# Box filter with its column sums in one fp32 tile instead of a pair of fp16 tiles

### What does this kernel compute?

```python
def _box_filter(x, r):          # r = 8, so k = 17
    C = x.shape[1]
    k = 2 * r + 1
    dn = ('NCHW', 'HWIO', 'NCHW')
    wx = jnp.full((1, k, 1, C), 1.0 / k, dtype=x.dtype)
    x = lax.conv_general_dilated(x, wx, window_strides=(1, 1), padding=[(0, 0), (r, r)], dimension_numbers=dn, feature_group_count=C)
    wy = jnp.full((k, 1, 1, C), 1.0 / k, dtype=x.dtype)
    x = lax.conv_general_dilated(x, wy, window_strides=(1, 1), padding=[(r, r), (0, 0)], dimension_numbers=dn, feature_group_count=C)
    return x

...
x = x + _L0_conv_ref(_gn(x), L0_conv_weight, L0_conv_bias)
x = x + _L1_conv_ref(_gn(x), L1_conv_coeff_real, L1_conv_coeff_imag, L1_conv_proj)
x = x + _L2_conv_ref(_gn(x))
x = x + _L3_conv_ref(_gn(x))
```

### What does the change do?

The column sums are copied from PSUM to SBUF once, in fp32, by ScalarE. VectorE no longer makes a low part. The second box pass multiplies fp32 sums by an fp32 band: four matmuls of 136 columns for a channel in fp32 where there were eight in fp16. Two fp32 copies of the band are written by VectorE once, before the loop. The first box pass now waits for ScalarE's read of its PSUM bank, no longer for VectorE's. `conv_mem` columns 2048 to 4096 hold the fp32 sums in four buffers, where the fp16 parts had been.

```diff
@@ -160,6 +160,7 @@
         energies = sb("energies", [P, 16])
         pcol = [sb(f"pcol{n}", [P, 4]) for n in range(2)]
         picked = sb("picked", [P, 2, G])
+        bands = sb("bands", [P, REACH])
         work = sb("work", [P, 9216])
 
         raw = [a[:, CB * KP * e:CB * KP * (e + 1)].rearrange("p (w k) -> p w k", w=CB)
@@ -205,7 +206,9 @@
             return [mem[:, at + 256 * e:at + 256 * (e + 1)].bitcast(F16).rearrange("p (a w) -> p a w", a=2) for e in range(4)]
 
         xhi, xlo = f16parts(conv_mem, 0), f16parts(conv_mem, 1024)
-        thi, tlo = f16parts(conv_mem, 2048), f16parts(conv_mem, 3072)
+        sums_t = [conv_mem[:, 2048 + 512 * e:2560 + 512 * e].rearrange("p (a w) -> p a w", a=2) for e in range(4)]
+
+        band = [bands[:, :], c("fh")[:, 0:REACH]]
 
         uws = [a.rearrange("p (c r n) -> p c r n", c=4, r=2) for a in (work[:, 5120:6144], conv_mem[:, 0:1024])]
         L1 = [work[:, 6144 + 512 * e:6656 + 512 * e].rearrange("p (c n) -> p c n", c=4) for e in range(3)]
@@ -229,7 +232,7 @@
                  "xb_clear xb_pool xb_dve mix_done y_act y_dve turned t_copied col_done u_ready "
                  "px_done px_read energy_done mean_ready groups_ready groups_done var_ready root_ready scales_ready "
                  "spec_done spec_added mean_read summed "
-                 "xhi_ready xlo_ready box1_done thi_ready tlo_ready box2_done box_added box_counted "
+                 "band_ready xhi_ready xlo_ready box1_done t_read box2_done box_added box_counted "
                  "u_started u_summed uw_ready rows1_done l1_ready l1_placed low2_done l2_ready l2_placed low3_done l3_placed wave_added right_added left_added")
         S = {n: sem(n) for n in names.split()}
         raw_in = [sem(f"raw_in{e}") for e in range(4)]
@@ -528,7 +531,7 @@
                 pe.wait_ge(S["xhi_ready"], n + 1)
                 pe.wait_ge(S["xlo_ready"], n + 1)
                 if n >= 2:
-                    pe.wait_ge(S["tlo_ready"], n - 1)
+                    pe.wait_ge(S["t_read"], n - 1)
                 for wh in range(2):
                     for r in range(2):
                         for x in (xhi, xlo):
@@ -537,17 +540,16 @@
                 last.then_inc(S["box1_done"], 1)
 
             def box2(n):
-                pe.wait_ge(S["thi_ready"], n + 1)
-                pe.wait_ge(S["tlo_ready"], n + 1)
+                if n == 0:
+                    pe.wait_ge(S["band_ready"], 1)
+                pe.wait_ge(S["t_read"], n + 1)
                 if n:
                     pe.wait_ge(S["box_added"], n)
                 for r in range(2):
                     for wh in range(2):
                         lo_, hi_ = ((0, REACH), (W - REACH, W))[wh]
-                        for t in (thi, tlo):
-                            last = mm(ps[:, 4, 256 * r + lo_:256 * r + hi_], t[n % 4][:, wh, 128 * r:128 * r + 128],
-                                      bw[:, wh, lo_:hi_], start=wh == 0 and t is thi, stop=wh == 1 and t is tlo,
-                                      skip_group_check=True)
+                        last = mm(ps[:, 4, 256 * r + lo_:256 * r + hi_], sums_t[n % 4][:, wh, 128 * r:128 * r + 128],
+                                  band[wh], start=wh == 0, stop=wh == 1, skip_group_check=True)
                 last.then_inc(S["box2_done"], 1)
 
             def rows1(m, half):
@@ -725,11 +727,11 @@
                 act.activation(xhi[n % 4].rearrange("p r w -> p (r w)"), X[1 - n // C % 2][:, n % C, :, :].rearrange("p r w -> p (r w)"),
                                ACT.Copy).then_inc(S["xhi_ready"], 1)
 
-            def sums_high(n):
+            def sums_out(n):
                 act.wait_ge(S["box1_done"], n + 1)
                 if n >= 4:
                     act.wait_ge(S["box2_done"], n - 3)
-                act.activation(thi[n % 4].rearrange("p h s -> p (h s)"), ps[:, 2 + n % 2, :], ACT.Copy).then_inc(S["thi_ready"], 1)
+                act.activation(sums_t[n % 4].rearrange("p h s -> p (h s)"), ps[:, 2 + n % 2, :], ACT.Copy).then_inc(S["t_read"], 1)
 
             def square(n):
                 act.wait_ge(S["box_added"], n + 1)
@@ -790,7 +792,7 @@
                 if 5 <= n < C * B + 5:
                     square(n - 5)
                 if 2 <= n < C * B + 2:
-                    sums_high(n - 2)
+                    sums_out(n - 2)
                 if n < C * B:
                     high(n)
                 k = image_of_stats(n, 8)
@@ -1125,6 +1127,9 @@
             dve.wait_ge(S["scales_ready"], 1)
 
 
+            v.tensor_copy(band[0], bw[:, 0, 0:REACH])
+            v.tensor_copy(band[1], bw[:, 1, W - REACH:W]).then_inc(S["band_ready"], 1)
+
             def image(n):
                 return X[1 - n // C % 2][:, n % C, :, :].rearrange("p r w -> p (r w)")
 
@@ -1137,11 +1142,6 @@
                     dve.wait_ge(x_in[1 - k % 2][ch // 4], x1_count(k))
                 dve.wait_ge(S["spec_done"], n + 1)
                 v.scalar_tensor_tensor(image(n), image(n), factor(0, n), ps[:, n % 2, :], ALU.mult, ALU.add).then_inc(S["spec_added"], 1)
-
-            def sums_low(n):
-                dve.wait_ge(S["thi_ready"], n + 1)
-                v.tensor_tensor(tlo[n % 4].rearrange("p h s -> p (h s)"), ps[:, 2 + n % 2, :], thi[n % 4].rearrange("p h s -> p (h s)"),
-                                ALU.subtract).then_inc(S["tlo_ready"], 1)
 
             def box_add(n):
                 dve.wait_ge(S["box2_done"], n + 1)
@@ -1239,8 +1239,6 @@
                         stage(m)
                 if n < C * B:
                     spec_add(n)
-                if 2 <= n < C * B + 2:
-                    sums_low(n - 2)
                 k = image_of_stats(n, 5)
                 if k is not None:
                     stats_reduce(k)
```

### Where does the old version spend its time?

One profiled execution on the slowest core, in us unless ns is written; L12 is line 12 of the kernel. 1 busy time (PEld: TensorE's weight loads), 2 busy tenths in 40 slices (PEclk: granted clock), 3 DMA queues, 4 the chain that ended last, 5 costly groups with the idle time before them and its releaser, 6 DMA issues. The chain is left out here.

```text
span 1154.1 us, 28531 instructions
## 1 busy us (share of the span) xinstructions
PE 1043.7 (90%) x11572; PEld 945.4 (82%) x11572; DVE 948.1 (82%) x2134; ACT 620.7 (54%) x1263; POOL 316.8 (27%) x212
## 2 busy tenths in 40 slices
PE   0699999999999999999896999899989999899675
PEld 0699999999999989999885888787768777787553
DVE  7488858878687858975777688999999999999985
ACT  5323362325423452213544677677876777777665
POOL 0244014420344024321030444333322323232000
PEclk9999999999999999999999999999998999999999
DMA  9664088516863297400004200003443344441244
GB/s 385 248 250 152 1 346 314 213 41 253 312 231 119 93 370 256 155 1 1 1 2 188 104 1 2 1 1 111 147 147 95 138 139 143 147 147 74 109 183 183
DMA packets 27454, 167.43 MB, mean 145 GB/s; under 512 B 3168, under 2 KB 3296, under 8 KB 11872
## 3 DMA queue, kind: packets, MB, share of 16 engines
q1 hardware_dynamic: 23904, 141.04, 33.5%
q10 hardware_dynamic: 3456, 25.17, 5.3%
HBM read 107.47 MB, written 58.72 MB: 144 GB/s over the span
## 5 line engine op out<-in xcount | busy, mean ns | idle before, releaser
L379 PE MATMUL ps<-Whi,conv_mem 128*128 128x128 f16 x2048 | 345.2, 220 | 9.0 <-DVE conv_mem L936 6.7
L380 PE MATMUL ps<-Wlo,conv_mem 128*128 128x128 f16 x2048 | 345.1, 220 | 0.0
L381 PE MATMUL ps<-Whi,conv_mem 128*128 128x128 f16 x2048 | 345.1, 220 | 0.0
L834 POOL TENSOR_TENSOR conv_mem<-x,conv_mem 128x512 f16<-128x512 f32 x128 | 148.4, 1160 | 312.5 <-ACT conv_mem L725 312.4
L379 PEld LDWEIGHTS ps<-Whi,conv_mem 128*128 128x128 f16 x2048 | 201.2, 98 | 9.6 <-DVE conv_mem L936 6.8
L381 PEld LDWEIGHTS ps<-Whi,conv_mem 128*128 128x128 f16 x2048 | 201.2, 98 | 0.0
L380 PEld LDWEIGHTS ps<-Wlo,conv_mem 128*128 128x128 f16 x2048 | 201.2, 98 | 0.0
L523 PE MATMUL ps<-cst,work 128*128 128x256 f32 x512 | 138.7, 395 | 0.0
L814 POOL TENSOR_TENSOR conv_mem<-conv_mem 128x1161 f16<-128x1161 f32 x31 | 71.9, 2320 | 235.6 <-ACT conv_mem L637 197.2
L535 PE MATMUL ps<-boxm,conv_mem 128*128 128x256 f16 x1024 | 134.3, 275 | 0.0
L953 DVE SCALAR_TENSOR_TENSOR x<-ps,small,x 128x1024 f32<-128x1024 f32 x64 | 82.2, 1284 | 57.0 <-PE ps L381 56.8
(11 more groups left out here) (214 smaller groups left out, 1948.8 us busy)
## 6 DMA issues: line engine op xcount, KB each, us to landing
x<-x_pairs SPq DMA_DIRECT2D x32, 1024.0 KB, 6.6
out<-x SPq DMA_DIRECT2D x32, 1024.0 KB, 4.8
x_dram<-x ACTq DMA_DIRECT2D x24, 1024.0 KB, 7.7
x<-x_dram SPq DMA_DIRECT2D x24, 1024.0 KB, 6.4
conv_mem<-x_blocks SPq DMA_DIRECT2D x32, 580.5 KB, 3.8
work<-x_blocks SPq DMA_DIRECT2D x32, 580.5 KB, 3.8
x<-coeff SPq DMA_DIRECT2D x8, 1024.0 KB, 7.4
cst<-const SPq DMA_DIRECT2D x1, 1282.0 KB, 22.0
```

What stands on the lines that cost most here:

```text
L379: mm(o, xh, Whi[:, d, :], start=d == 0, stop=False)
L380: mm(o, xh, Wlo[:, d, :], start=False, stop=False)
L381: last = mm(o, xl, Whi[:, d, :], start=False, stop=d == 3)
L834: gp.tensor_tensor(xlo[n % 4].rearrange("p r w -> p (r w)"), X[1 - n // C % 2][:, n % C, :, :].rearrange("p r w -> p (r w)"), xhi[n % 4].r ...
```

### What were the times without the change?

| what | value |
|---|---|
| time, median of 3 runs | 1153.28 us (1153.12 to 1155.81) |
| time of the profiled execution | 1155.95 us |
| its span | 1154.1 us |
| TensorE busy | 1043.7 us (90%) |
| VectorE busy | 948.1 us (82%) |
| ScalarE busy | 620.7 us (54%) |
| GpSimd busy | 316.8 us (27%) |
| second box pass on TensorE (L548) | 1024 matmul passes, first at 643.4 us, last at 1077.9 us |
| low part of the sums on VectorE (L1143) | 128 instructions, 684 ns each, 87.5 us |
| high part of the sums on ScalarE (L732) | 593 ns each between 800 and 1000 us |

### What happened to the run time?

Slower: a run takes 1.4% more time than it did.

| | before | after |
|---|---|---|
| time, median of 3 runs | 1153.28 us | 1169.75 us |
| ratio (95% interval) | | 1.0136 (1.0113 to 1.0159) |
| time of the profiled execution, its span | 1155.95, 1154.1 us | 1170.24, 1168.4 us |
| TensorE busy | 1043.7 us | 1076.0 us |
| VectorE busy | 948.1 us | 871.6 us |

The kernel became 16.5 us (1.4%) slower, which is clear of the noise. The profiled execution of before lies 2.7 us above its median and that of after 0.5 us above, so the two traces differ by 14.3 us only.

The account below looks back on a forecast made before the run. TensorE was taken to bound the kernel up to step 41, then VectorE, with TensorE taking over after the change; +18.5 us and +11 to +15 us, band copy under 1 us, made +32 us: 1185 us, range 1174 to 1195.

Parts of the forecast that it names:

- TensorE alone is the limit until the pyramid joins: Up to step 41: TensorE is busy for all 20 of 20 us, 2.44 us a channel.
- An fp32 call of 136 columns is two passes at 0.12 us, +0.45 us a channel: Second box pass: four fp32 calls make eight passes, 0.98 us a channel; +18.5 us over 41 channels of the first regime.
- TensorE takes over from VectorE in the pyramid groups: Groups of four channels, pyramid in loop: TensorE needs 15.5 us, VectorE about 12.3; +11 to +15 us on 22 groups.
- The waits at the image ends stay as they are: Image ends, where statistics go around three engines: waits stay about as they are.
- The part behind the last box pass stays as it is: Behind 1078 us: the time stays about as it is.

### Why the direction was right and the size wrong

The main cause of the measured outcome: the second box pass in fp32 holds TensorE for 0.93 us a channel instead of 0.53 us, and TensorE is either already the limit (before the wavelet pyramid of the next layer joins the loop) or becomes it. With the fp32 passes and VectorE's instruction both kept, the kernel took 1175.7 us against 1153.6 us before; with VectorE's instruction taken out and the fp16 passes kept, it took 1121.7 us. The latter leaves the low part of the sums out. The change pays the first and can collect only a small part of the second:

| | VectorE makes the low part | VectorE does not |
|---|---|---|
| second pass in 8 fp16 passes | 1153.6 us | 1121.7 us |
| second pass in fp32 | 1175.7 us | 1169.8 us |

VectorE's relief is worth 31.9 us beside fp16 passes and 5.9 us beside fp32 passes. The fp32 passes cost 22.1 us where VectorE keeps its instruction and 48.1 us where it doesn't.

The forecast was 1185 us (1174 to 1195). The measured 1169.75 us is on the forecast side, 1.4% above before, and below the range. The forecast rise was 32 us; of the 15.5 us that did not come, about 4.4 belong to the first stage, about 4.7 to the pyramid groups and about 6 to the image ends (where an image of 32 channels is finished and its statistics are turned into scales). Step by step:

- **TensorE alone is the limit until the pyramid joins: right.** The first 32 channels took 2.48 us each before (2.44 had been read) and 2.88 us with the change, and with VectorE's instruction alone taken out exactly what they took before.
- **An fp32 call of 136 columns is two passes at 0.12 us, +0.45 us a channel: right in kind, too large.** Eight passes took 0.93 us, 0.116 each. Against 0.53 us that is +0.40 us. The 0.12 had been scaled from passes with a slow first pair, and eight times 0.12 is 0.96 us, not the 0.98 us of the forecast. Up to step 41 of the loop the forecast was 41 times 0.45, 18.5 us, and 14.1 us came: the box additions are four steps behind, so only 37 channels had passed, and 37 times 0.40 is 14.8 us. The Trainium skill, FP8 and Floating Point Precision, section TensorE Precision Notes, counts true fp32 as four passes through the array. The traces agree in sum: a call of 136 columns takes 0.93 / 4 = 0.232 us as two records, and eight fp16 passes of 136 columns took 0.47 us at the shortest, 0.059 us each, a quarter.
- **TensorE takes over from VectorE in the pyramid groups: right, with the growth too large.** The forecast set 15.5 us a group against 15.0, and +0.5 to +0.7 us. It is 15.28 against 14.92 us (two groups: 30.57 and 29.85). That is +0.36 us a group, some 8 us on 22 groups, where 11 to 15 had been forecast.
- **The waits at the image ends stay as they are: wrong, and the step that failed.** An image end cost before 5.1 and 3.9 us over two regular groups (34.98 and 33.72 against 29.85 us), and 1.2 us each with the change (31.79 against 30.57). The reason given, that statistics go around three engines, does not account for them: they were for the most part VectorE's own work. At the second end twelve small instructions of VectorE took 2.96 us and four more 1.35 us (849.90 to 851.25 us), 4.3 us together, and they counted because VectorE was the limit: with the box addition put ahead of the twelve in the kernel before, and the clock full, an image end still cost 2.6 us over two groups (32.45 against 29.85 us). Once it has slack, they run mostly beside TensorE, which waited 3.35 us there before and 0.76 us with the change. With VectorE's instruction put back into the changed kernel the ends took 6.0 us more in the trace and the kernel 5.9 us more in its median, while the regular groups did not move. So it is VectorE's relief that pays back here, and not TensorE's slower pace: with fp32 passes and VectorE's instruction kept, the kernel was 22.1 us slower than before, and the first stage and the groups alone make 14.1 + 8.3 = 22.4 us. Those 1175.7 us lie inside the forecast range; what took the changed kernel out of it is the pay-back at the image ends, which the forecast had put at nothing.
- **The part behind the last box pass stays as it is: right.** It took 75.5 us and 75.7 us.

Of the traces' 14.5 us over the loop, the first part gives +14.1, the groups about +8.3 and the image ends about -7.9, as the remainder. In the medians, which differ by 16.5 us, the pay-back is about 6 us, since the profiled execution of before was one of its slower ones.

The half clock behind the pauses was a small part in the medians. The trace of before shows a lower clock at each of three image ends (0.50 of full in the lowest 2 us at each), behind pauses of TensorE of 3.3 to 3.6 us; with the box addition of the channel put ahead of the twelve small instructions in the kernel before, the clock stayed full and the kernel gained 1.7 us (ratio 0.9984, 0.9975 to 0.9994). How those 1.7 us divide between the clock and the shorter pauses stays open. In the traces the same edit took 5.1 us off the loop, 2.4 us of them because the profiled execution of before lay that much above its median.

### What carries over to other kernels?

Before an operation is traded from one engine to another, compute the work of each engine for one period in every stage, by the distances between starts: the trade was 0.40 us of TensorE against 0.68 us of VectorE a channel, and it loses because the engine that pays had only 14.92 - 13.75 = 1.2 us of slack in a group of four channels (1.6 us were added) and none at all in the first stage (13.75 us is a group with VectorE's instruction taken out and the fp16 passes kept). When a limit changes hands, look also at the rare stretches: serial small instructions at an image end cost their full time only on the engine that is the limit. Here the worthwhile half was the relief of VectorE; taken alone, without the low part, it was worth 31.9 us, and that is the room a cheaper way to carry precision would have.

### What did the runs show of the hardware?

The fp32 matmul records follow their columns here: those of 124, 128 and 136 columns start 0.11 to 0.12 us apart and those of 256 columns about 0.22 us apart.

VectorE and GpSimd, each reading two operands in SBUF, waited for each other. VectorE's addition of 1016 columns (L1200) took 1.20 to 1.22 us wherever no subtraction of GpSimd (L834 in the kernel before) was running when it began. Where one was, the addition ended 1.06 to 1.09 us after GpSimd's end, in each of the 17 to 19 cases of each of the five traces. It goes the other way round too. The rows are from the kernel before, and then two pairs from the run with VectorE's relief alone; in the last pair VectorE was first:

```profile
771.79 1.16 POOL L834 TENSOR_TENSOR conv_mem<-x,conv_mem 128x512 f16<-128x512 f32 x1 [2.48 <-ACT conv_mem L725]
772.24 1.78 DVE L1200 TENSOR_TENSOR work<-work,x 128x1016 f32<-128x1016 f32 x1
...
780.64 1.15 POOL L834 TENSOR_TENSOR conv_mem<-x,conv_mem 128x512 f16<-128x512 f32 x1 [0.80 <-ACT conv_mem L725]
780.83 2.04 DVE L1200 TENSOR_TENSOR work<-work,x 128x1016 f32<-128x1016 f32 x1
...
766.95 1.21 DVE L1200 TENSOR_TENSOR work<-work,x 128x1016 f32<-128x1016 f32 x1
767.00 2.18 POOL L834 TENSOR_TENSOR conv_mem<-x,conv_mem 128x512 f16<-128x512 f32 x1 [2.48 <-ACT conv_mem L725]
```

GpSimd's first instruction ends at 771.79 + 1.16 = 772.95 us and VectorE's at 774.02 us, 1.07 us later; in the last pair GpSimd ends 1.02 us behind VectorE's end at 768.16 us and takes 2.18 us instead of 1.16. So an instruction's mean length depends on what the other engine happens to be doing. With the relief alone, between 760 and 960 us, the two had these means:

```profile
L834 POOL TENSOR_TENSOR conv_mem<-x,conv_mem 128x512 f16<-128x512 f32 x58 | 89.7, 1547 | 112.7 <-ACT conv_mem L725 112.7
...
L1200 DVE TENSOR_TENSOR work<-work,x 128x1016 f32<-128x1016 f32 x14 | 26.9, 1920 | 0.0
```

and in the changed kernel, between 800 and 1000 us, these:

```profile
L836 POOL TENSOR_TENSOR conv_mem<-x,conv_mem 128x512 f16<-128x512 f32 x52 | 63.0, 1212 | 137.1 <-ACT conv_mem L727 137.1
...
L1200 DVE TENSOR_TENSOR work<-work,x 128x1016 f32<-128x1016 f32 x13 | 17.9, 1376 | 0.0
```

The Trainium skill, SBUF — State Buffer, section SBUF: two separate sides, says that VectorE and GpSimd share a pair of ports that one of them locks for a whole instruction, among others where VectorE has two SBUF inputs against a GpSimd instruction that reads SBUF. The traces agree, with the 1.06 to 1.09 us above. In the kernel before, VectorE was the limit in the pyramid groups, and its addition of 1016 columns took 1.78 us in most of them instead of 1.21; what that costs the kernel is not shown, as no run takes it away. At the second image end one of the twelve small instructions took 1.13 us instead of the 0.17 us that it took in the changed kernel, and ended at 863.42 us, when GpSimd's instruction had ended at 863.39 us.
